# Denominators kept once per head, column groups in the self-attention's value product, three stored parts in four buffers, and no loops, in a transformer block with top-k cross attention

**Profile.** How to read it: one execution, slowest core, us unless ns; L and a number is a source line. 1 busy time by engine, 2 the same in 40 slices (tenths; PEclk the granted TensorE clock), 3 DMA queues, 4 the chain that set the end, 5 groups by cost and what they waited for, 6 DMA issues and landing times. The chain is left out here.

```text
span 1781.9 us, 36073 instructions
## 1 busy us (share of the span) xinstructions
PE 1405.1 (79%) x10454; PEld 782.0 (44%) x10454; DVE 1285.3 (72%) x6089; ACT 1029.9 (58%) x1509; POOL 1043.9 (59%) x1002
## 2 busy tenths in 40 slices
PE   6777755886553888888888888888888888369888
PEld 3554533775321444444444444444444444235555
DVE  2444435444776999999999999999999998134552
ACT  1232221333012899999999999999999998211111
POOL 0222221113133899998989998889888899344320
PEclk8898875999665899999999999999999999689999
DMA  5666674563225122222222222222222222223210
GB/s 167 186 214 211 204 219 101 136 140 96 88 94 159 32 55 54 54 54 54 54 54 54 55 55 54 54 54 55 54 54 54 54 54 81 66 87 106 82 36 12
DMA packets 240641, 158.15 MB, mean 89 GB/s; under 512 B 145591, under 2 KB 206653, under 8 KB 239933
## 3 DMA queue, kind: packets, MB, share of 16 engines
q1 hardware_dynamic: 240446, 155.95, 31.9%
HBM read 85.38 MB, written 70.53 MB: 87 GB/s over the span
## 5 line engine op out<-in xcount | busy, mean ns | idle before, releaser
L1070 DVE MAX8 cand<-S 128x8 f32<-128x101 f32 (+1 forms) x4096 | 768.5, 255 | 12.3 <-DVEq L1130 8.4
L1186 ACT ACTIVATE W<-psB 128x512 f32<-128x512 f32 (+1 forms) x832 | 468.0, 638 | 71.7 <-PE psB L1259 70.1
L1025 POOL TENSOR_SCALAR N<-S,next 128x1601 bf16<-128x1601 f32 x256 | 412.0, 1609 | 43.0 <-DVE next L1091 23.0
L1029 POOL TENSOR_SCALAR N<-N 128x1601 bf16<-128x1601 bf16 x256 | 390.9, 1527 | 49.2 <-POOL N L1025 39.4
L1168 ACT COPY S<-psS 128x1601 f32<-128x1601 f32 x256 | 389.8, 1523 | 41.7 <-PE psS L1234 30.5
L1256 PE MATMUL psB<-Q,K 99*128 99x512 bf16 (+1 forms) x832 | 320.6, 385 | 31.7 <-POOL N L1029 25.8
L1259 PE MATMUL psB<-negbig,N 128*128 128x128 bf16 (+1 forms) x3328 | 323.1, 219 | 0.0
L1234 PE MATMUL psS<-K,Q 96*128 96x512 bf16 (+1 forms) x1024 | 223.5, 342 | 113.3 <-ACT S L1168 96.4
L1259 PEld LDWEIGHTS psB<-negbig,N 128*128 128x128 bf16 (+1 forms) x3328 | 259.8, 99 | 99.8 <-issue 1.6
L1272 PE MATMUL psO<-W,VO 128*32 128x512 f32 x1536 | 205.4, 607 | 0.7 <-ACT W L1186 0.7
L368 POOL TENSOR_TENSOR Pt<-R,Pt 128x512 bf16<-128x512 f32 (+1 forms) x56 | 58.9, 1052 | 202.0 <-DVE Pt L362 202.0
(11 more groups left out here) (121 smaller groups left out, 1893.7 us busy)
## 6 DMA issues: line engine op xcount, KB each, us to landing
K<-kc_d SPq DMA_DIRECT2D x64, 300.2 KB, 2.9
oc_d<-OL SPq DMA_DIRECT2D x256, 64.0 KB
odd<-oc_d SPq DMA_DIRECT2D x24, 512.0 KB, 4.7
kc_d<-Pt SPq DMA_DIRECT2D x24, 384.0 KB, 3.4
vc_d<-vhc SPq DMA_DIRECT2D x4, 1664.0 KB, 6.8
VO<-vc_d SPq DMA_DIRECT2D x64, 104.0 KB, 3.5
cs<-in_ctx_dram SPq DMA_DIRECT2D x4, 1536.0 KB
kc_d<-Pt SPq DMA_DIRECT2D x24, 256.0 KB, 3.9
```

The costliest lines, as they stand in the source:

```text
L1025: nc.gpsimd.tensor_scalar(N[r][w][:, 0:LC], S[r][w][:, 0:LC], -1.0, next8[r][:, w, 7:8], ALU.mult, ALU.add).then_inc(s_half, 1)
L1029: nc.gpsimd.tensor_scalar(N[r][w][:, 0:LC], N[r][w][:, 0:LC], FAR, 0.0, ALU.min, ALU.max).then_inc(s_pick, 1)
L1070: run = nc.vector.max(cand[:, w, 8 * c:8 * c + 8], S[r][w][:, c * RUN:min(LC, (c + 1) * RUN)])
L1186: nc.scalar.activation(W[0:rows[kt], slot(k, kt), :], psB[bank(k, j)][0:rows[kt], :], ACT.Exp).then_inc(s_e, 1)
```

**Old kernel.**

| | before |
|---|---|
| time, median of 3 runs | 1786.81 us (1785.49 to 1788.86) |
| the profiled execution, its own time | 1783.66 us |
| its span in the profile | 1781.9 us |
| instructions | 36073 |
| busy: TensorE matmul / VectorE / ScalarE / GpSimd | 79% / 72% / 58% / 59% |
| DMA | 158.15 MB in 240641 packets |

**Task.**

```python
def _ln(x):                       # EPS = 1e-6, over the last axis
    x32 = x.astype(jnp.float32)
    m = x32.mean(-1, keepdims=True)
    v = jnp.mean((x32 - m) ** 2, axis=-1, keepdims=True)
    return ((x32 - m) * jax.lax.rsqrt(v + EPS)).astype(x.dtype)

def _self_attn(h, w_qkv, b_qkv, w_so, b_so):          # windows of 128, shifted by 64
    qkv = jnp.roll(h @ w_qkv + b_qkv, -SHIFT, axis=1).reshape(B, L // WIN, WIN, 3, H, D)
    q, k, v = (qkv[:, :, :, 0], qkv[:, :, :, 1], qkv[:, :, :, 2])
    scores = jnp.einsum('bnqhd,bnkhd->bnhqk', q, k) / jnp.sqrt(jnp.float32(D))
    o = jnp.einsum('bnhqk,bnkhd->bnqhd', jax.nn.softmax(scores, axis=-1), v).reshape(B, L, C)
    return jnp.roll(o, SHIFT, axis=1) @ w_so + b_so

def _topk_cross_attn(h, ctx, w_q, b_q, w_kv, b_kv, w_co, b_co):
    q = (h @ w_q + b_q).reshape(B, L, H, D)
    k, v = both halves of (ctx @ w_kv + b_kv), each (B, 1601, H, D)
    scores = jnp.einsum('bqhd,bkhd->bhqk', q, k) / jnp.sqrt(jnp.float32(D))
    top_s, top_i = jax.lax.top_k(scores, TOPK)        # 16 of 1601
    attn = jax.nn.softmax(top_s, axis=-1)             # times the 16 values of top_i, summed
    return o @ w_co + b_co

def _swiglu(h, w_m1, b_m1, w_m2, b_m2):
    u = h @ w_m1 + b_m1
    return jax.nn.silu(u[..., :HID]) * u[..., HID:] @ w_m2 + b_m2

m = jax.nn.silu(mod) @ w_ada + b_ada                  # nine (4, 1, 256) parts: shift, scale, gate x 3
x = x + _self_attn(_ln(x) * (1 + sc_msa) + sh_msa, ...) * g_msa
x = x + _topk_cross_attn(_ln(x) * (1 + sc_mca) + sh_mca, context, ...) * g_mca
x = x + _swiglu(_ln(x) * (1 + sc_mlp) + sh_mlp, ...) * g_mlp
```

**Modification.**

- Queries and keys are stored as three parts instead of six slots, one store each; the load puts them into the six slots with three reads instead of one. The buffers of the parts are four instead of two.
- Context transposes of the next batch have PSUM banks of their own.
- The self-attention's value product waits for all four heads of a group and writes them into four column groups of 32 rows, in an accumulator of 128 rows that is copied and stored once. The values stand beside ones in 32 columns instead of 64, with no zeros.
- The denominators are fetched once per head and query, as 128 x 64 for a batch; they are inverted in that shape, the inverses go to DRAM and come back copied to 16 rows each. The products of values' sums and inverses go to GpSimd (in the self-attention for three of four batches beside the heads).
- Keys and values of the cross attention's first four heads, and the constant rows beside them, are set during the self-attention; it loads only queries at its start.
- Batch 0's partial sums of the cross attention are fetched at head 28 and added on VectorE after the last head; GpSimd does the others in the MLP.
- All loops are unrolled.

```diff
-        qs_d = nc.dram_tensor("qs_d", [U * HD, COMBO, L], BF16)
-        ks_d = nc.dram_tensor("ks_d", [U * HD, COMBO, L], BF16)
+        qs_d = nc.dram_tensor("qs_d", [PARTS, HD, U, L], BF16)
+        ks_d = nc.dram_tensor("ks_d", [PARTS, HD, U, L], BF16)
         vs_d = nc.dram_tensor("vs_d", [U, P, NT * HD], F32)
-        qc_d = nc.dram_tensor("qc_d", [U * HD, COMBO, L], BF16)
-        kc_d = nc.dram_tensor("kc_d", [U * HD, COMBO, LC], BF16)
+        qc_d = nc.dram_tensor("qc_d", [PARTS, U * HD, L], BF16)
+        kc_d = nc.dram_tensor("kc_d", [PARTS, U * HD, LC], BF16)
         vc_d = nc.dram_tensor("vc_d", [U, P, NK * HD], F32)
-        os_d = nc.dram_tensor("os_d", [2, U * HD, L], F32)
-        oc_d = nc.dram_tensor("oc_d", [QUADS, 2, U * HD, L], F32)
+        os_d = nc.dram_tensor("os_d", [U, 2, HD, L], F32)
+        oc_d = nc.dram_tensor("oc_d", [U, QUADS, 2, HD, L], F32)
...
-                 "Pt": [sbuf(s, f"Pt{k}", [P, PARTS, L], BF16) for k in range(2)]}
+                 "Pt": [sbuf(s, f"Pt{k}", [P, PARTS, L], BF16) for k in range(NPT)]}
             for n in ("prod", "biased", "part1", "rest", "part2", "part3"):
                 t[n] = sem(s, "s_" + n)
-            t["parted"] = [sem(s, f"s_parted{k}") for k in range(2)]
+            t["parted"] = [sem(s, f"s_parted{k}") for k in range(NPT)]
             return t
...
+            g = J * b + j
+            T, R, Pt = t["T"][j % 2], t["R"][j % 2], t["Pt"][g % NPT]
             first = 0 if up else PARTS - 1
-            g = J * b + j
             dve.wait_ge(t["biased"], at(g + 1))
-            dve.wait_ge(t["parted"][j % 2], at(16 * PARTS * (J // 2 * b + j // 2)))
+            dve.wait_ge(t["parted"][g % NPT], at(16 * PARTS * (g // NPT)))
...
-        def split_sync(sp, t, b, J, j, n, dram, chunk, c0, up):
+        def split_sync(sp, t, b, J, j, n, dram, chunk, c0, rows_of):
...
-            for c, m in ((0, 3), (3, 2), (5, 1)):
-                a = 0 if up else PARTS - m
-                sp.dma_start(dram[bass.ds(b * C + chunk * P, P), c:c + m, c0:c0 + n],
-                             t["Pt"][j % 2][:, a:a + m, 0:n]).then_inc(t["parted"][j % 2], 16)
+            for a in range(PARTS):
+                sp.dma_start(rows_of(dram, a, b, chunk)[:, :, c0:c0 + n],
+                             t["Pt"][(J * b + j) % NPT][:, a, 0:n]).then_inc(t["parted"][(J * b + j) % NPT], 16)
+        def self_rows(dram, a, b, chunk):
+            return dram[a, :, bass.ds(b * HEADS + chunk * (P // HD), P // HD), :].rearrange("d u l -> u d l")
+        def context_rows(dram, a, b, chunk):
+            return dram[a, bass.ds(b * C + chunk * P, P), :].rearrange("(o r) l -> o r l", o=1)
+        def combinations(up):
+            return [(c, m, 0 if up else PARTS - m) for c, m in ((0, 3), (3, 2), (5, 1))]
...
-                nc.vector.tensor_tensor(t["oT"][:, :, :], t["oU"][:, :, :], t["oR"][:, :, :], ALU.mult
-                                        ).then_inc(t["divided"], 1)
+        HB = P // HD
+        FD = HEADS * L // P
+        def fetch_sums(sp, dst, src, u0, sem_):
+            for k in range(KC):
+                sp.dma_start(dst[:, k, :], src[u0 + k * HB:u0 + (k + 1) * HB, :, :]).then_inc(sem_, 16)
+        def fetch_denominators(sp, dst, src):
+            sp.dma_start(dst, src.rearrange("u (e f) -> u e f", f=FD)).then_inc(s_den, 16)
+        def store_inverses(sp, n):
+            sp.wait_ge(s_inv, at(n + 1))
+            sp.sem_inc(s_held, 1)
+            sp.dma_start(rec_d[n, :, :].rearrange("u (e f) -> u e f", f=FD), rec[:, :]).then_inc(s_rec, 16)
+        def fetch_inverses(sp, n):
+            sp.wait_ge(s_rec, at(16 * (n + 1)))
+            sp.sem_inc(s_held, 1)
+            for k in range(KC):
+                sp.dma_start(oR[:, k, :], rec_d[n, k * HB:(k + 1) * HB, :].rearrange("h (o l) -> h o l", o=1)
+                             .to_broadcast([HB, HD, L])).then_inc(s_oR, 16)
         def head_major(ap):
...
-                    body(b, True)
-                body(B - 1, False)
+                for b in range(B):
+                    body(b, b < B - 1)
...
-                    if not start:
-                        pe.wait_ge(t["hready"], at(KC * b))
                     for g in range(NG):
...
-        o = divide_buffers(top)
+        oU = sbuf(top, "oU", [P, KC, L])
+        oR = sbuf(top, "oR", [P, KC, L])
+        den = sbuf(top, "den", [P, QUADS, FD])
+        dsum = sbuf(top, "dsum", [P, FD])
...
+        oTs = [wm1[:, b * KC // B, b * KC % B * L:(b * KC % B + KC) * L].rearrange("p (k l) -> p k l", l=L)
+               for b in range(B)]
+        s_den, s_dsum, s_inv, s_rec, s_oU, s_oR, s_divided = (sem(top, n) for n in (
...
+        def load_keys(sp, u, k):
+            for c, m, a in combinations(False):
+                sp.dma_start(KX[k][c * HD:(c + m) * HD, :], kc_d[a:a + m, bass.ds(u * HD, HD), :]
+                             ).then_inc(s_lx[k], 16)
+            sp.dma_start(VX[k][:, :, 0:HD], vc_d[bass.ds(u, 1), :, :].rearrange("o p n -> p (o n)")
+                         .rearrange("p (t d) -> p t d", d=HD)).then_inc(s_lx[k], 16)
...
             Q = [sbuf(s, f"Q{k}", [P, G * L], BF16) for k in range(NS)]
             K = [sbuf(s, f"K{k}", [P, G * L], BF16) for k in range(NS)]
             V = [sbuf(s, f"V{k}", [P, G, NT * HD]) for k in range(NS)]
-            VO = [sbuf(s, f"VO{k}", [P, G * NT, 4 * HD]) for k in range(NS)]
-            W = sbuf(s, "W", [P, 2, L])
-            OL = [sbuf(s, f"OL{y}", [4 * HD, L]) for y in range(2)]
+            VO = [sbuf(s, f"VO{k}", [P, G * NT, 2 * HD]) for k in range(NS)]
...
-                for k in range(NS):
-                    body(NG - NS + k, k, NG // NS - 1, NS - 1 - k)
+                for g in range(NG):
+                    body(g, g % NS, g // NS, min(NS, NG - 1 - g))
             @block.sync
             def _(sp):
                 set_to_one(sp)
                 def load(g, k):
-                    rows = bass.ds(g * (G * HD), G * HD)
-                    for dst, src in ((K[k], ks_d), (Q[k], qs_d)):
-                        sp.dma_start(dst[0:KROWS, :].rearrange("r (u l) -> r u l", l=L),
-                                     src[rows, :, :].rearrange("(u d) c l -> (d c) u l", d=HD)).then_inc(s_ld[k], 16)
+                    for dst, src, up in ((K[k], ks_d, False), (Q[k], qs_d, True)):
+                        for c, m, a in combinations(up):
+                            sp.dma_start(dst[c * HD:(c + m) * HD, :].rearrange("r (u l) -> r u l", l=L),
+                                         src[a:a + m, :, bass.ds(g * G, G), :].rearrange("a d u l -> (a d) u l")
+                                         ).then_inc(s_ld[k], 16)
                     sp.dma_start(V[k][:, :, :], vs_d[bass.ds(g * G, G), :, :].rearrange("u p n -> p u n")
                                  ).then_inc(s_ld[k], 16)
                 def body(g, k, i, left):
-                    for r in range(G // 2):
-                        n = g * 2 + r
-                        sp.wait_ge(s_ol, at(n + 1))
+                    b = i - 1
+                    if k == 0 and i:
+                        for y in range(2):
+                            sp.wait_ge(s_st[y], at(16 * (HEADS // G // 2) * i))
+                        sp.wait_ge(s_divided, at(b))
                         sp.sem_inc(s_held, 1)
-                        for z in range(2):
-                            sp.dma_start(os_d[z, bass.ds(n * 2 * HD, 2 * HD), :],
-                                         OL[r][z * 2 * HD:(z + 1) * 2 * HD, :]).then_inc(s_st[r], 16)
+                        fetch_denominators(sp, den[:, 0, :], os_d[b * HEADS:i * HEADS, 1, 0, :])
+                        fetch_sums(sp, oU, os_d[:, 0, :, :], b * HEADS, s_oU)
+                    sp.wait_ge(s_ol, at(g + 1))
+                    sp.sem_inc(s_held, 1)
...
+                    sp.dma_start(os_d[g * G:(g + 1) * G, :, :, :].rearrange("u z d l -> (u z d) l"), OL[g % 2][:, :]
+                                 ).then_inc(s_st[g % 2], 16)
                     if left == NS:
                         load(g + NS, k)
-                    if left == NS - 1:
-                        for r in range(G // 2):
-                            sp.wait_ge(s_st[r], at(32 * (HEADS // G)))
-                        divide_sync(sp, o, 0, os_d)
+                    if k == 1 and i:
+                        store_inverses(sp, b)
+                    if k == 2 and i:
+                        fetch_inverses(sp, b)
+                    if i == 2:
+                        load_keys(sp, k, k)
                 for k in range(NS):
...
-                groups(pool, front)
+                def quotient(b):
+                    pool.wait_ge(s_oU, at(16 * KC * (b + 1)))
+                    pool.wait_ge(s_oR, at(16 * KC * (b + 1)))
+                    pool.sem_inc(s_held, 1)
...
+                def body(g, k, i, left):
+                    front(g, k, i, left)
+                    if i == 1:
```

(204 more changed lines are left out.)

144 lines of the change are left out of this document (56 added, 88 removed).

**After the run.** The kernel now needs 3.3% less time.

| | before | after |
|---|---|---|
| time, median | 1786.15 us (1784.5 to 1788.86) | 1727.61 us (1726.22 to 1729.7) |
| ratio, 95% interval | | 0.9672 (0.9655 to 0.9689) |
| span of the profiled execution | 1781.9 us | 1725.3 us |
| DMA | 158.15 MB | 133.72 MB |

What follows compares the result with a forecast made beforehand. No one engine was taken to bound the kernel; each stage has its own limit. Terms 40 + 20 + 33 + 25 + 4 + 27 + 10 - 3 = 156 us took 1786.8 to about 1631 us, range 1588 to 1674.

Steps and rivals of the forecast that it cites:

- 53 us of gain: Self-attention stage, from its first load to the query stage's first weight load: forecast difference -53 us.
- 18 forecast: Self-attention's value product: four column groups side by side should cut TensorE's cost from 69.8 us to about 18.
- loads, maxima and the transposed shift then bind: minus 33: Self-attention: TensorE sheds 50 us in the value product, but these other limits leave a gain of 33 us.
- minus 20: Into the self-attention: TensorE's 31.6 us wait for ones and zeros falls to 11 us, without zeros and with narrower ones.
- two a batch stand in VectorE's serial path: minus 22: Query stage: reciprocals of 3332 ns delay VectorE; three batches of 6.7 us and the 1.2 us multiply go, 22 us gained.
- Two small terms: Minus 3 us at the query stage's start; minus 4 us from keys loaded ahead and no fills before the cross attention.
- instead of 40: Projection stage: VectorE's 76.0 us wait for stores goes, TensorE limits near 85% busy; about 40 us off 240.
- against +3: Cross attention, about 940 us, is VectorE's scan; the change only adds some 3 us of small sums and reciprocals.
- The feared side: Loads and unrolled instructions hold up SyncE's queue; 64 heads grow 3 us each, other gains halve, about 1900 us; slower 0.03.
- against -27: Cross attention's end, 50 us: partial sums move under the heads or onto VectorE after its last one, minus 27 us.
- at most 7% of 220 us can go: MLP: TensorE is busy 92.84 of 100 us, which caps the gain; with GpSimd's chain of sums shorter, minus 10 us.

**Why the prediction was wrong.**

The kernel became 58.5 us faster, 1786.15 to 1727.61, and the forecast was 156 us. The direction was right. The main cause of the shortfall is one stage: the self-attention became 47.1 us longer, where I had 53 us of gain.

- **The self-attention, 100 us of the miss.** The forecast took TensorE's saving in the value product and assumed that the rest would close up behind it. The saving came: 69.8 us of matmuls became 27.6, against 18 forecast, and 27.6 includes matmuls at the lower clock; at the 1.08 us of a group at the full clock the 16 groups would take 17.3 us, an estimate. But the change also moved the product of a group half a group later, and the load of the group four ahead hangs behind that product's copy-out. Copy-out, seven loads, scores and product became a ring of 11.9 us a group, against 8.4 before. Issuing the same loads half a group earlier gave 1678.12 us, with 5.4 us a group at first; moving only the product and its copy-out back into their group gave 1678.22. The failed step is "loads, maxima and the transposed shift then bind: minus 33": I named loads as a bound, and did not ask when each is issued and when it is wanted. The diff showed both. From the first scores to the last copy-out the kernel before took 155.0 us and the kernel after 189.8: plus 34.8 where I had minus 33.
- **The rest of that stage, and where even the mended one falls short.** With the earlier load the stage takes 170.1 us, against 172.2 before. First, the fills before the first scores: the forecast let TensorE's wait for them shrink from 31.6 to 11 us, minus 20; it shrank to 21.6 us, and between the marks of this stage only 4.3 us of that show. Second, its end: 21 us from the last copy-out to the next stage, against 4.3 before, a term the forecast did not have. GpSimd waited 14 us there for inverses that go through DRAM and back, then multiplied, then added four biases. With the biases first, the kernel took 1711.1 us, 16.5 less. Third, the groups themselves: with the earlier load they take 140.7 us, 14.3 less than before and not 33. After the first groups they wait for loads again, 16.6 us from 280 to 345 us; what delays those loads is open.
- **The query stage.** The step "two a batch stand in VectorE's serial path: minus 22" was wrong (its own figures give 21.3, or 23.7 with a multiply in each batch). With plain copies in place of the reciprocals the kernel before took the same time, 0.9997 of it. Two of 3.3 us and the multiply ran while TensorE and ScalarE made the queries that VectorE needs next. In the kernel after the work is gone and the wait has taken its place: in this stage VectorE's first cast of a split waited 29.2 us in all for the queries from ScalarE, against 7.7 before. From the query stage's first weight load to the cross attention's first scores the kernel gained 7.1 us of 29. Two small terms came true, 2.8 us to the first normalization against 3, and 3.9 us from the last one to the first scores against 4; the keys loaded ahead are in the second, since the first scores come 4.1 us after the first load is issued, where it was 7.2. The three batches between them gained 0.5 us.
- **The projections.** The mechanism was right and the size too small: 60.6 us instead of 40. The forecast was that VectorE's wait for stored parts, 76.0 us, would go and leave TensorE 85% busy. It went to 5.4 us; from 100 to 200 us TensorE was busy 93.89 of 100 us, and its clock was granted in full, against 0.86 before. Four buffers against two are worth 41.4 us of it by the trace, and with two buffers the wait for landed stores is back at 50.2 us while the DMA engines are only 48% busy. With the halved bytes, then, the stage with two buffers waits for the landing of single transfers, not for bandwidth; in the kernel before, at 70%, the two were not told apart. A store of 128 KB of parts took 1.8 us from issue to landing in the query stage. The Trainium skill, "DMA: Bandwidth & Descriptors", section "Anatomy of one DMA — SWDGE (gpsimd) path", holds that the fixed part of a transfer is mostly the receipt of its last bytes. It says so of transfers issued by GpSimd; these are issued from SyncE, and no run here shows how the 1.8 us are made up.
- **The cross attention.** +3.3 us against +3 looks right, and no more than that can be said: in five traces of the changed kernel and its variants this stage took 972.0 to 976.3 us, against 973.0 before, so the small sums cost less than the scatter. The feared side, seven loads a head and the unrolled program's instructions holding up the queue for 3 us a head, did not come.
- **Its end, and the MLP.** Together -39.3 against -37, by two errors that offset each other: -21.9 against -27, and -17.4 against -10. VectorE adds the first batch's parts right after its last head, and the MLP's first output matmul follows the last copy-out by 4.0 us, not 25.9. For the MLP the forecast held that at most 7% of 220 us can go, about 15 us, by one window in which TensorE was busy 92.84 of 100. Over the whole stage TensorE was idle 32.7 of 225.6 us, and 18.2 of 208.3 after; in the window from 1600 to 1700 us it was then busy 96.58 of 100 us.

Kept whole, the account is: forecast -156; self-attention 100 less gained, query stage 22 less, projections 21 more, the rest 2 more. That leaves -57, and the traces show -56.6. Of the 100, the groups are 68, the stage's end 17 and the fills 16.

**What to carry to other kernels.**

When work is moved or batched to save engine time, follow every wait that hangs behind its end. A buffer's refill has a lead time, from the point where it is issued to the point where its data are wanted, and it must exceed issue plus landing; here the lost half group of lead cost 50 us, and issuing the load half a group earlier gave it back. An operation on a busy engine is worth its own length only if the engine's next operation was already ready: look at what the next one waited for, and after the change expect a wait in its place. Buffers that come free only when a store has landed can hold a pipeline with the DMA engines half idle, as here at 48%; count buffers by latency as well as by bandwidth. And a window is not a stage: a ceiling read from one stretch of 100 us was too low for the 226 us around it.

**What the runs showed of the hardware.**

- A loss by waiting was enlarged by the clock. In the self-attention TensorE's granted clock was 1.00 at 86% busy before, 0.68 at 55% after, and with the earlier loads 0.91 at 69% in the first part and 0.69 at 62% in the second. The same 32 matmul records took 1.08 us at the full clock and 1.94 us in the waiting ring.
- Column groups in float32: four heads' products of 128 columns for four windows took 1.08 us together at the full clock, where one head's took 1.06 to 1.09 us in the kernel before.
- A reciprocal on VectorE took 3332 ns for 128x512 and 554 ns for 128x64: a sixth for an eighth of the elements.
- VectorE's four normalizations of a batch (128x256 each) took 1.38 us with GpSimd idle, 3.88 us while GpSimd added a bias to a batch (3.70 us in the kernel before), and 5.91 us with a quotient behind the bias. The one quotient that GpSimd does in the query stage thus made VectorE's normalizations 2.0 us longer, and the distance to the next batch's was 24.5 us, against 23.4 for the batch before:

```profile
442.64 1.38 DVE L301 TENSOR_SCALAR xn<-xs,mv,rs 128x256 f32<-128x256 f32 x4 [1.56 <-POOL rs L310]
...
486.91 5.91 DVE L301 TENSOR_SCALAR xn<-xs,mv,rs 128x256 f32<-128x256 f32 x4 [1.59 <-POOL rs L310]
487.65 2.34 POOL L133 TENSOR_TENSOR xs<-xs,gb 128x1024 f32<-128x1024 f32 x1
489.95 2.39 POOL L1426 TENSOR_TENSOR wm<-oU,oR 128x1024 f32<-128x1024 f32 x1
```

  The Trainium skill, "SBUF — State Buffer", section "Who interferes with whom", says that VectorE's scalar operations in a two-port mode and GpSimd take one port pair in turn, each for a whole instruction. The trace agrees as far as it goes: beside a bias of 2.34 us the four took 2.5 us longer, beside a further quotient of 2.39 us another 2.0 us. That these normalizations ran in such a mode no run shows.
